# Loading the q and k columns of the QKV weight through ScalarE's queue in a fused transformer and Mamba block

**Profile.** The page is one execution under the profiler, slowest core; times in us unless marked ns, Lnnn a source line. Parts: engine busy times, 40 slices in busy tenths (PEclk is TensorE's granted clock), DMA queues, the critical chain, the costliest instruction groups (busy, mean ns, idle before and its releaser), DMA issues.

```text
span 313.7 us, 2514 instructions; the slowest of 8 cores (310.3 to 313.7 us)
## 1 busy us (share of the span) xinstructions
PE 235.9 (75%) x876; PEld 111.6 (36%) x876; DVE 263.2 (84%) x239; ACT 143.1 (46%) x201; POOL 159.6 (51%) x68
## 2 busy tenths in 40 slices
PE   6796799999999994437757466557738575379994
PEld 6651321228786440112212122112304231124863
DVE  4059868877454899999999999999999999998653
ACT  2174889874863894712723116332131313000592
POOL 3065483000302188578757985787577878740110
PEclk9997999999999998597978779777897687959999
DMA  6994000000000699800000000000000000000001
GB/s 175 306 285 143 3 0 2 0 3 1 2 0 8 171 290 282 329 0 0 0 0 1 0 2 1 0 0 1 0 0 0 0 0 0 0 0 0 2 0 67
DMA packets 5902, 16.28 MB, mean 52 GB/s; under 512 B 672, under 2 KB 3488, under 8 KB 4864
## 3 DMA queue, kind: packets, MB, share of 16 engines
q1 hardware_dynamic: 5888, 16.09, 17.0%
HBM read 15.50 MB, written 0.59 MB: 51 GB/s over the span
## 4 chain that ended last, share of the span: by engine, by line
DVE 34%; PE 32%; POOL 15%; issue 9%; ACT 6%; DMA 3%; SPq 0%; DVEq 0%; POOLq 0%; ACTq 0%
DVE arena L854 12%; DVE arena L839 11%; POOL arena L374 11%; PE ps L1147 5%; PE ps L974 4%; POOL xt L374 4%; PE ps L1123 4%; PE ps L1264 3%; DMA wqkv<-in_w_qkv 3%; DVE xt L839 3%; PE ps L1001 3%; PE ps L1029 2%; PE ps L943 2%; DVE arena L834 2%; PE ps L918 1%
## 5 line engine op out<-in xcount | busy, mean ns | idle before, releaser
L1264 PE MATMUL ps<-arena,cst 128*128 128x512 f32 x128 | 87.4, 824 | 64.4 <-DVE arena L854 64.2
L374 POOL TENSOR_TENSOR arena<-qk,arena 128x1024 f32<-128x1024 f32 x23 | 92.7, 4034 | 32.6 <-DVE arena L854 30.4
L1264 PEld LDWEIGHTS ps<-arena,cst 128*128 128x128 f32 x128 | 28.2, 241 | 118.7 <-DVE arena L854 90.5
L854 DVE TENSOR_TENSOR arena<-arena 128x1024 f32<-128x1024 f32 x23 | 67.3, 2929 | 0.1
L532 ACT ACTIVATE arena<-h_lo,vec 128x511 f32<-128x511 f32 x48 | 31.8, 712 | 73.3 <-DVE arena L839 73.0
L839 DVE TENSOR_TENSOR_SCAN arena<-arena 128x1024 f32<-128x1024 f32 x22 | 56.4, 2568 | 0.0
L374 POOL TENSOR_TENSOR xt<-qk,arena 128x1024 f32<-128x1024 f32 x8 | 31.6, 3949 | 10.3 <-DVE arena L854 10.3
L479 ACT ACTIVATE arena<-ps 128x1536 f32<-128x1536 f32 (+1 forms) x22 | 30.3, 1415 | 3.6 <-PE ps L1123 3.0
L312 POOL TENSOR_TENSOR xb<-xb,rows 128x1024 f32<-128x1024 f32 x2 | 4.7, 2354 | 45.3 <-ACT xb L397 30.1
L619 DVE TENSOR_TENSOR h_lo<-hid,h_hi 128x512 f16<-128x512 f32 x16 | 11.4, 710 | 12.7 <-ACT hid L430 12.7
L532 ACT ACTIVATE qk<-h_lo,vec 128x511 f32<-128x511 f32 x16 | 10.7, 713 | 24.1 <-DVE xt L839 24.1
(11 more groups left out here) (150 smaller groups left out, 349.8 us busy)
## 6 DMA issues: line engine op xcount, KB each, us to landing
arena<-bc_rows SPq DMA_DIRECT2D x8, 1024.0 KB, 17.9
h_hi<-in_w1t SPq DMA_DIRECT2D x1, 1024.0 KB, 14.2
h_lo<-in_w2t SPq DMA_DIRECT2D x1, 1024.0 KB, 15.5
win<-in_w_in SPq DMA_DIRECT2D x1, 1024.0 KB, 12.0
wqkv<-in_w_qkv SPq DMA_DIRECT2D x1, 768.0 KB, 9.0
xa<-in_x SPq DMA_DIRECT2D x2, 256.0 KB, 3.5
arena<-in_rope SPq DMA_DIRECT2D x1, 512.0 KB, 10.0
parts<-in_parts SPq DMA_DIRECT2D x1, 512.0 KB, 11.5
```

The costliest lines, as they stand in the source:

```text
L374: g.tensor_tensor(*du_times_b(i), ALU.mult).then_inc(s["dbu"], 1)
L854: v.tensor_tensor(chs[:, i % RING, :, :], states[i % DEEP], cbc[:, n, :].unsqueeze(1).to_broadcast([P, PD, SEQ]), ALU.mult).then_inc(s["ch ...
L1264: ins = mm(ps[:, Y_BANK[q * PD + e], :], ident, chs[:, i % RING, e, :], start=(n == 0), stop=(n == NS - 1))
```

**Old kernel.**

| | us |
|---|---|
| time, median of 3 runs | 319.79 (318.37 to 325.01) |
| span of the profiled execution, slowest core | 313.7 |
| spans of its 8 cores | 310.3 to 313.7 |
| TensorE busy | 235.9 |
| VectorE busy | 263.2 |
| ScalarE busy | 143.1 |
| GpSimd busy | 159.6 |
| DMA of wqkv in the chain that ended last | 9.0 |

**Task.**

```python
x = x + attention(layernorm(x), w_qkv, q_scale, k_scale, w_proj, b_proj)   # 16 heads of 16
x = x + ffn(layernorm(x), W1, b1, W2, b2)                                  # ternary weights
x = x + mamba(layernorm(x), W_in, K_conv, W_x, W_dt, A_log, D, W_out)      # selective scan
x = x + ffn(layernorm(x), W1, b1, W2, b2)

# in attention:
qkv = einsum('bnc,cd->bnd', x, w_qkv)      # w_qkv: 256 x 768, columns q | k | v
q, k = rope(rmsnorm(q, q_scale)), rope(rmsnorm(k, k_scale))
out = softmax(q @ k.T * HEAD_DIM ** -0.5) @ v
```

**Change tried.** The load of wqkv is cut in two. cst and the q and k columns (512 KB) are issued by ScalarE, ahead of its table load; the v columns (256 KB) go on the sync engine's queue, behind vec and rope. TensorE waits for wqk before the q and k products, and for wv before the v products.

```diff
-        loads = "x0 x1 cst wqkv rope vec parts w1 w2 rows win wx wdt wproj wout".split()
+        loads = "x0 x1 cst wqk wv rope vec parts w1 w2 rows win wx wdt wproj wout".split()
@@ block.sync
             for h in range(HALVES):
                 load(f"x{h}", xa[:, h * HT:(h + 1) * HT, :], x3[:, h * HT:(h + 1) * HT, :])
-            load("cst", cst[:, :], t["cst"])
-            load("wqkv", wqkv[:, :, :], t["w_qkv"].rearrange("(c p) n -> p c n", p=P))
             load("vec", vec[:, :], t["vec"])
             load("rope", rope[:, :, :], t["rope"])
+            load("wv", wqkv[:, :, 2 * DIM:3 * DIM], t["w_qkv"].rearrange("(c p) n -> p c n", p=P)[:, :, 2 * DIM:3 * DIM])
             load("parts", parts[:, :, :, :], t["parts"])
@@ block.scalar
             a = nc.scalar
+            act.dma_start(cst[:, :], t["cst"]).then_inc(s["ld_cst"], LD)
+            act.dma_start(wqkv[:, :, 0:2 * DIM], t["w_qkv"].rearrange("(c p) n -> p c n", p=P)[:, :, 0:2 * DIM]).then_inc(s["ld_wqk"], LD)
             a.preload_act_table_set(EXP_LN)
@@ block.tensor
             ln_transposes(0, 0)
-            pe.wait_ge(s["ld_wqkv"], LD)
+            pe.wait_ge(s["ld_wqk"], LD)
@@ qkv_step
                 elif k <= HALVES:
+                    pe.wait_ge(s["ld_wv"], LD)
                     pe.wait_ge(s["qk_v"], k + 1)
```

**Forecast.** The prediction took the start to be bound by loads, the first QKV products waiting for wqkv. Products starting at about 9.8 us and ending near 16.4 instead of 17.97 gave -1.5 us, from 319.8 to 318.2 us, range 316.0 to 320.8.

**Outcome.** The edit cost 2.9% of the run time.

| | before | after |
|---|---|---|
| time, median, us | 319.79 (317.97 to 326.41, 5 executions) | 327.09 (326.40 to 328.36, 5 executions) |
| ratio | 1 | 1.0288, 95% interval 1.0219 to 1.0356 |
| span of the profiled execution, us | 313.7 | 324.6 |
| TensorE busy, us | 235.9 | 250.4 |
| VectorE busy, us | 263.2 | 262.8 |

The kernel became slower by 2.9%. With all five executions of each, the medians are 7.3 us apart.

What follows compares the result with a forecast made beforehand.

Steps and rivals of the forecast that it cites:

- That the kernel waits for wqkv at its start, and that the start passes to the end: First QKV products start at 11.31 us when wqkv lands; a gain there reaches the end almost undiminished through waits without slack.
- When the q and k columns land: Some 1,280 KB over both queues takes about 8 us, plus 1 to 2 us until landing: 9.0 to 10.2 us.
- That x1, the second half of x, comes only 1 to 2 us late, its cost hidden under the first half's products: At the start, x1's half of xt is ready at about 11 us, under the first half's 8 products (3.3 us).
- That the 16 products keep their 6.66 us: TensorE's first q and k products start at about 9.8 us and end near 16.4 instead of 17.97.
- The strongest way to the other side: Early sync-queue loads crowd the second queue: x0, x1 2 to 3 us late, wqk after 11.3, start 1.5 later, 321.3 us.
- The sum: Over the whole kernel, -1.5 us from the earlier start of the first products; v's weight load costs nothing.

**Why the prediction was wrong.**

The prediction was 318.2 us, 1.5 us faster, from an earlier start of the first q and k products; the kernel took 327.09 us.

- **That the kernel waits for wqkv at its start, and that the start passes to the end: right.** With the q and k columns issued only once the first half of x had landed, the first q and k products started 6.5 us later than before, and the cores that were not held at a low clock took about 7 us longer.
- **When the q and k columns land: right.** Forecast 9.0 to 10.2 us; they landed near 9.1 us. The 1 to 2 us until landing in that sum were an estimate; the shortest time from issue to landing in the trace of the kernel before is 1.7 us, for a store of 64 KB.
- **That x1, the second half of x, comes only 1 to 2 us late, its cost hidden under the first half's products: wrong, and the first step that failed.** The second queue took its bandwidth from x: over the eight cores the two together moved 145 GB/s in the first 6 us, one alone 133, as medians. x1 came 3.2 us late (statistics at 8.7 us, before 5.4). And nothing hides it, for VectorE takes the statistics of both halves before it normalizes the first, and TensorE transposes both before its first product, so even the first half's products came only after x1. The 16 first q and k products started at 12.0 us where 9.8 was forecast; before it was 10.2 as a median, and 11.31 on the core that the forecast was read from.
- **That the 16 products keep their 6.66 us: too large a term.** It was read from one core; the eight had 3.7 to 6.7 us, between 231 and 416 ns for each product, and 5.6 us as a median. After the change it was 4.6 us, which gave 1.0 of the 1.9 us back. At the start the change costs 0.9 us and not -1.5.
- **The strongest way to the other side: half right.** It had x0 and x1 2 to 3 us late and the start 1.5 us later (3.2 and 1.9 us were measured for x1 and the start), but with the weights landing last, after 11.3 us. They landed at 9.1; it was x1 itself that set the start.
- **The clock: not in the forecast at all, and most of the outcome.** The sum took every stage behind the start to keep its length. Pairs of neighbouring cores were held at a granted clock of 0.81 ("held pairs") through attention and the first feed-forward, where TensorE is busy throughout (59.5 us or more of the 60 from 50 to 110 us, on all cores after the change), and took 90.3 us between the first scores and the first scan, against 79.1 us on cores at 1.00 in the same execution. The slowest core sets the time, so one held pair is enough. Before the change 15 of 25 executions had one, after it 13 of 13 (p = 0.007 if both had the same frequency; of those run side by side on one chip 9 of 13 and 8 of 8, p = 0.12).

The main cause of the measured 2.9% is this: every execution after the change had a pair of cores held at 0.81, and is compared with executions of the kernel before without one. With a held pair in both, the medians are 325.3 us before (15 executions) and 327.0 us after (13), so 1.7 us, or 0.5%, is what the change costs where the clock is alike; the kernel before without one has a median of 318.3 us (10 executions), so the held pair itself is worth 7.0 us. 7.0 and 1.7 make 8.7 us, 2.7% of 318.3 us. The spans of the cores agree: where the clock was above 0.83, the longer cores of the pairs have a median of 312.8 us before and 314.2 us after, in held pairs 323.5 and 324.8 us. The excess at the start, 0.9 us in the profiled executions, is over half of that; the rest was not traced.

The 7.3 us between the first medians are in part luck: only 2 of those 5 executions before had a held pair, in the later ones 13 of 20. With 8 executions after and 13 before on one chip the medians were 326.74 and 325.17 us, 1.6 us or 0.5% apart.

Why the change makes a held pair more frequent is not settled. Neither of two things is needed or enough by itself: the second queue (with x1 moved behind the weights on one queue, 4 of 4 executions had a held pair, and the kernel before has them too) and the late x1 (an execution with cst and the whole weight on ScalarE's queue had x1 at 8 to 10.5 us and no held pair). What goes along with it best is TensorE's idle time ahead of its first products: 61 of 152 pairs were held in the five kernels where it was 3.5 us or more (the changed one among them), 27 of 148 in the four where it was 2.4 us or less (the one before among them). The kernels have 11 warming products, matmuls without use that keep TensorE busy ahead of its transposes. With 28 of them in place of 11 in the changed kernel 6 of 24 pairs were held, without them 24 of 52. With x1 behind the weights on one queue, 37 warming products in place of 11 took the held pairs from 10 of 16 to 0 of 24, but that kernel also had a pause of TensorE of 1.7 to 2.5 us among its first scores, which may be the reason. And the kernel before, made idle in the same way with its loads on time, came between the two, 11 of 32, and its median did not move (325.10 us against 325.17).

What lowers the granted clock of a pair was not shown either. It does not go by the die: in the profiled execution after the change cores 2 and 3 were at 1.00 from 34 to 110 us while 0 and 1, on the same die, were at 0.81.

**What to carry to other kernels.**

A second DMA queue gave little bandwidth here (145 GB/s against 133 in the first 6 us, 247 against 256 in the next 1.5); it decided who waits, and what it held up was the load that everything else depended on. So before a load is moved ahead, find the last input of its consumer and see which loads that input shares the engines with: here cutting the load in two on the same queue brought the weights forward without touching x. And where a kernel keeps TensorE busy on all cores, look at the granted clock of every core in several executions before a difference of 2% is put down to the edit. A mean over the whole span is not enough for that: pairs with a mean of 0.80 to 0.82 had their low clock in some kernels early, at a cost of 9 to 11 us, and in others only at the end, at a cost of 3 to 5 us.

**What the runs showed of the hardware.**

- In the ten profiled executions, one of each kernel and two of the changed one, the granted clock from 50 to 110 us was 0.81 or 0.99 to 1.00, and it came by pairs of neighbouring cores: in the profiled execution after the change 0 and 1 as well as 4 and 5 were at 0.81 from 34 to 110 us, the other four at 1.00. A pair can be at 1.00 there and at 0.81 in the last feed-forward, as cores 0 and 1 of the changed kernel in its later profile (1.00 from 34 to 110 us on core 0, 0.81 from 280 to 312 us, spans some 5 us above those of cores 2 and 3).
- Ten held pairs were 13 to 15 us longer than the others, nine of them at a mean clock of 0.73 to 0.77; none of these was traced.
- A load of 512 KB issued at 3.85 us on the second queue, which had carried only cst, with vec, rope, wv, parts and w1 already issued on the first, moved nothing between 4 and 8 us and landed near 16.6 us; issued at 1.21 us it landed near 9.1 us.
- The same 16 matmuls took 3.7 to 6.7 us on the eight cores of one execution of the kernel before, and 3.69 us on every core of the changed kernel with 28 warming products, where TensorE idled 1.8 us at most ahead of them (with 37 of them and x1 behind the weights on one queue, seven cores took 3.69 us and the one that had idled 2.0 us took 5.31). The core that took 6.7 us shows a granted clock of 1.00 up to 20 us, as do the one that took 3.7 us and one that took 5.3; the other five show 0.50 for a stretch of 3.4 us or more between 7.5 and 16.6 us. So at the start the recorded clock alone does not tell the pace; the durations do.
